# Row maxima of attention scores: copied out of PSUM by ScalarE, masked by GpSimd, reduced by VectorE; three smaller moves in the order of work

## The edit

A maximum round was read by VectorE alone: it added the causal mask to the two diagonal blocks while it copied them to SBUF, took the maximum of the third block from PSUM, and then the maxima of the masked copy. Now ScalarE copies all three blocks to SBUF, GpSimd masks the two diagonal blocks there in place, and VectorE takes all maxima with one reduction from SBUF. Besides, the rotation of the tail's projection (`QKt`) on VectorE stands before the routing work instead of behind it, the ranks of the routing (`RK`, `position`) stand at the end of a turn, the second value projection (`V1`) stands after the tail's maxima, and the second rotary addition on GpSimd stands behind the last mask.

```diff
-STEADY = [("PV1", 4), ("PV2", 4), ("X", 1), ("E0", 0), ("V0", 1), ("V1", 1), ("QK0", 1), ("UT0", 4), ("UT1", 4), ("QK1", 1),
-          ("KQt0", "1"), ("KQt1", "1"), ("E1", 0), ("XTt", "0"), ("ATt", "8"), ("UTt", "7"), ("PV0", 3),
-          ("AT", 4), ("RK", "12"), ("QKt", "0"), ("KQ0", 1), ("KQ1", 1), ("MT", 2), ("Vt", "0"), ("KQ2", 1), ("WO", 4),
-          ("WOt", "8")]
+STEADY = [("PV1", 4), ("PV2", 4), ("X", 1), ("E0", 0), ("V0", 1), ("QK0", 1), ("UT0", 4), ("UT1", 4), ("QK1", 1),
+          ("KQt0", "1"), ("KQt1", "1"), ("E1", 0), ("XTt", "0"), ("ATt", "8"), ("UTt", "7"), ("V1", 1), ("PV0", 3),
+          ("AT", 4), ("QKt", "0"), ("KQ0", 1), ("KQ1", 1), ("MT", 2), ("Vt", "0"), ("KQ2", 1), ("WO", 4),
+          ("WOt", "8"), ("RK", "12")]
...
 # TensorE, before it fills the next round
+                    elif last[0] == "M":
+                        pe.wait_ge(copied_apart, JG * b + int(last[1]) + 1)
                     else:
-                        pe.wait_ge(r_emptied, 4 * b + 1 + ("M0", "M1", "M2", "T").index(last))
+                        pe.wait_ge(r_emptied, b + 1)
...
 # TensorE, behind maxs_tail (was behind V0)
+                if t.pre is not None:
+                    project("V1", t.pre, xnT, w_qkv, 1, slice(2 * D, 3 * D + NE))
...
 # ScalarE: round 0 at the start of a turn, 1 behind weights 0, 2 behind weights 1
+            def copy_apart(b, j):
+                if j or b:
+                    act.wait_ge(capped_read, JG * b + j)
+                act.wait_ge(r_filled, RND[f"M{j}", b] + 1)
+                act.activation(capped[:], R[:, :, 0:3 * P], ACT.Copy).then_inc(copied_apart, 1)
...
 # GpSimd: round 0 before causal 0, 1 before rope_add 0, 2 before rope_add 1 (and behind causal 1 and the tails' copy)
+            def cap(b, j):
+                pool.wait_ge(copied_apart, JG * b + j + 1)
+                for at in (0, 2 * P):
+                    x = capped[:, :, at:at + P]
+                    pool.affine_select(x, x, [[0, GH], [-1, P]], ALU.is_ge, BIG, base=0, channel_multiplier=1).then_inc(capped_set, 1)
...
 # VectorE
-            def reduce_max(b, j):
-                dve.wait_ge(r_filled, RND[f"M{j}", b] + 1)
+            def reduce_capped(b, j):
                 if j == 0 and b:
                     dve.wait_ge(g_filled[bank("MT", b - 1)], nth("MT", b - 1))
-                x = nm[:, :, 0:HEADS].rearrange("p k (j h) -> p h k j", h=GH)[:, :, :, j]
-                x1 = nm1[:].rearrange("p (j h) -> p h j", h=GH)[:, :, j]
-                blocks = R[:, :, 0:3 * P].rearrange("p h (r k) -> p h r k", k=P)
-                if j or b:
-                    dve.wait_ge(capped_read, JG * b + j)
-                dve.tensor_tensor(capped[:], blocks[:, :, 0:3:2, :],
-                                  masks[:].rearrange("p (a b k) -> p a b k", a=1, b=1).broadcast_to([P, GH, 2, P]), ALU.add).then_inc(capped_set, 1)
-                dve.tensor_reduce(x1, blocks[:, :, 1, :], AX.X, ALU.max, negate=True).then_inc(r_emptied, 1)
-                dve.wait_ge(capped_set, JG * b + j + 1)
-                dve.tensor_reduce(x, capped[:], AX.X, ALU.max, negate=True).then_inc(capped_read, 1)
+                dve.wait_ge(capped_set, 2 * (JG * b + j + 1))
+                dve.tensor_reduce(nm[:, :, in_slots(j)].rearrange("p r h -> p h r"), capped[:].rearrange("p h (r k) -> p h r k", k=P),
+                                  AX.X, ALU.max, negate=True).then_inc(capped_read, 1)
...
 # VectorE, behind the tail's maxima (was the last but two of a turn); position(...) went the other way, to the end
+                if t.tail[0] is not None:
+                    g = t.tail[0]
+                    if g:
+                        dve.wait_ge(rrt_ready, g)
+                    rotate("QKt", g, 2, ropeAt[:], ropeBt[:])
```

More of the change, by code:

```diff
@@ L256, in attention @@
         identb = sb("identb", [P, P], BF16)
-        masks = sb("masks_f", [P, P])
         tmask_f = sb("tmask_f", [P, TL])
-        capped = sb("capped", [P, GH, 2, P])
+        capped = sb("capped", [P, GH, 3 * P])
         tmask = sb("tmask", [P, TL], BF16)
@@ L287, in attention @@
         V = [sb(f"V{i}", [P, 2, HEADS, HD + 1]) for i in range(4)]
-        nm = sb("nm", [P, 2, HEADS + GH])
-        nm1 = sb("nm1", [P, HEADS])
+        nm = sb("nm", [P, 3, HEADS + GH])
         mT = sb("mT", [HEADS + GH, 2, 2 * P], F32R)
@@ L336, in attention @@
         r_filled, r_emptied = sem("r_filled"), sem("r_emptied")
-        capped_set, capped_read = sem("capped_set"), sem("capped_read")
+        copied_apart, capped_set, capped_read = sem("copied_apart"), sem("capped_set"), sem("capped_read")
         steps = sem("steps")
@@ L361, in attention @@
         first = ((w_emb, "w_emb"), (base, "base"), (biasb, "biasb"), (ident, "ident"))
-        loads = ((w_r, "w_r"), (w_oT, "w_oT"), (w_qkv, "w_qkv"), (cosw, "cosw"), (sinw, "sinw"), (masks, "masks"), (tmask_f, "tmask"), (slots, "slots"))
+        loads = ((w_r, "w_r"), (w_oT, "w_oT"), (w_qkv, "w_qkv"), (cosw, "cosw"), (sinw, "sinw"), (tmask_f, "tmask"), (slots, "slots"))
         later = ((w_o, "w_o"), (K.before, "before"), (K.consts, "rconsts"))
@@ L679, in _ @@
                     project("V0", t.pre, xnT, w_qkv, 0, slice(2 * D, 3 * D + NE))
-                    project("V1", t.pre, xnT, w_qkv, 1, slice(2 * D, 3 * D + NE))
                     project("QK0", t.pre, xnT, w_qkv, 0, slice(0, 2 * D))
@@ L726, in _ @@
                     turn_tokens("ATt", t.tail[8], attt, 1)
-                if t.tail[12] is not None and not t.hurried:
-                    rank(t.tail[12])
                 if t.tail[0] is not None:
@@ L739, in _ @@
                     for k in range(2):
-                        mm = pe.transpose(g[0:HEADS + GH, tok(k)], nm[:, k, :], ident[:])
+                        mm = pe.transpose(g[0:HEADS + GH, tok(k)], nm[:, 2 * k, :], ident[:])
                     filled("MT", t.mid, mm)
@@ L752, in _ @@
                     project("WOt", t.tail[8], atttT, w_o, 0, slice(0, DV))
+                if t.tail[12] is not None and not t.hurried:
+                    rank(t.tail[12])
         @block.scalar
@@ L799, in _ @@
             for t in map(Turn, range(TURNS)):
+                if t.mid is not None:
+                    copy_apart(t.mid, 0)
                 if t.fin is not None:
@@ L809, in _ @@
                     weights(t.at, 0)
+                if t.mid is not None:
+                    copy_apart(t.mid, 1)
                 if t.pre is not None:
                     copy_values("V0", t.pre, 0)
-                    copy_values("V1", t.pre, 1)
                 if t.at is not None:
                     weights(t.at, 1)
+                if t.mid is not None:
+                    copy_apart(t.mid, 2)
                 if t.tail[1] is not None:
@@ L832, in _ @@
                     copy_tokens("ATt", t.tail[8], atttT, 1)
+                if t.pre is not None:
+                    copy_values("V1", t.pre, 1)
                 if t.at is not None:
@@ L947, in _ @@
                     root(LN2T, t.tail[9], 1)
+                if t.mid is not None:
+                    cap(t.mid, 0)
                 send(t.t, 0)
@@ L954, in _ @@
                     root_stdt(0)
+                if t.mid is not None:
+                    cap(t.mid, 1)
                 if t.pre is not None:
@@ L960, in _ @@
                 if t.pre is not None:
-                    rope_add(t.pre, 1)
                     b = t.pre
@@ L966, in _ @@
                     pool.tensor_copy(HX[b % 3][:, :, :, 2 * P:S], HXt[:, :, :, b % 4, :].bitcast(F32)).then_inc(tails_copied, 1)
+                if t.mid is not None:
+                    cap(t.mid, 2)
+                if t.pre is not None:
+                    rope_add(t.pre, 1)
                 if t.new is not None:
@@ L1030, in emptied, with in_slots @@
                 ins.then_inc(g_emptied[bank(use, i)], 1)
-            def reduce_max(b, j):
-                dve.wait_ge(r_filled, RND[f"M{j}", b] + 1)
+            def in_slots(j):
+                return slice(GH * j, GH * j + GH)
+            def reduce_capped(b, j):
                 if j == 0 and b:
                     dve.wait_ge(g_filled[bank("MT", b - 1)], nth("MT", b - 1))
-                x = nm[:, :, 0:HEADS].rearrange("p k (j h) -> p h k j", h=GH)[:, :, :, j]
-                x1 = nm1[:].rearrange("p (j h) -> p h j", h=GH)[:, :, j]
-                blocks = R[:, :, 0:3 * P].rearrange("p h (r k) -> p h r k", k=P)
-                if j or b:
-                    dve.wait_ge(capped_read, JG * b + j)
-                dve.tensor_tensor(capped[:], blocks[:, :, 0:3:2, :],
-                                  masks[:].rearrange("p (a b k) -> p a b k", a=1, b=1).broadcast_to([P, GH, 2, P]), ALU.add).then_inc(capped_set, 1)
-                dve.tensor_reduce(x1, blocks[:, :, 1, :], AX.X, ALU.max, negate=True).then_inc(r_emptied, 1)
-                dve.wait_ge(capped_set, JG * b + j + 1)
```

(41 more changed lines are left out.)

## What the kernel has to compute

```python
h = _L0_tok_ref(x, W, b, cls_token, pos_embed)             # patches @ W, + positions
h = jnp.concatenate([h, txt], axis=1)                      # 32 x 274 x 192
...
q = rope(X @ Wq + bq); k = rope(X @ Wk + bk); v = X @ Wv + bv    # X = layernorm(h)
scores = jnp.einsum('bqhd,bkhd->bhqk', qh, kh) / jnp.sqrt(jnp.float32(hd))
scores = jnp.where(causal[None, None, :, :], scores, -jnp.inf)
weights = jax.nn.softmax(scores, axis=-1)                  # needs the maximum of each row
out = jnp.einsum('bhqk,bkhd->bqhd', weights, vh).reshape(B, S, D)
h = h + out @ Wo + bo
...
h = h + ffn(layernorm(h))                                  # 4 common and 4 unique experts, routed
```

## Where the time went without the edit

| | before |
|---|---|
| median of 3 runs | 1395.73 us (1392.85 to 1410.3) |
| profiled execution: time, span | 1403.45 us, 1401.7 us |
| busy in the span: TensorE, VectorE, ScalarE, GpSimd | 84%, 70%, 40%, 47% |
| busy from 270 to 470 us: TensorE, VectorE, ScalarE, GpSimd | 173.82, 170.14, 84.35, 95.10 of 200 us |
| busy from 470 to 670 us: the same | 176.45, 170.25, 83.76, 100.11 of 200 us |
| busy from 1000 to 1200 us (experts): the same | 166.30, 100.28, 81.65, 93.51 of 200 us |

### One profiled run, no edit

The page is one execution under the profiler, slowest core; times in us unless marked ns, Lnnn a source line. Parts: engine busy times, 40 slices in busy tenths (PEclk is TensorE's granted clock), DMA queues, the critical chain, the costliest instruction groups (busy, mean ns, idle before and its releaser), DMA issues. The chain is left out here.

```text
span 1401.7 us, 33145 instructions
## 1 busy us (share of the span) xinstructions
PE 1172.1 (84%) x12334; PEld 989.9 (71%) x12334; DVE 975.7 (70%) x2211; ACT 565.7 (40%) x1039; POOL 658.2 (47%) x1097
## 2 busy tenths in 40 slices
PE   6788888888988988888889887638998768989983
PEld 5667767666767767766767665538998767989983
DVE  3777887887898887898887887567975323445432
ACT  1235434434434433533534432323553423545540
POOL 2243343344544544445445543435426463654564
PEclk8899999999999999999999996759998988999997
DMA  6101211212322322222232221386766464776640
GB/s 192 39 21 40 74 38 43 76 54 77 106 71 77 107 69 76 84 92 77 76 100 74 71 68 56 103 314 236 256 227 194 143 199 144 258 234 236 215 167 25
DMA packets 85141, 168.64 MB, mean 120 GB/s; under 512 B 17119, under 2 KB 58470, under 8 KB 84977
## 3 DMA queue, kind: packets, MB, share of 16 engines
q1 hardware_dynamic: 71312, 140.47, 31.4%
q0 software_dynamic: 13664, 26.00, 5.2%
HBM read 124.00 MB, written 45.45 MB: 121 GB/s over the span
## 5 line engine op out<-in xcount | busy, mean ns | idle before, releaser
L1864 ACT ACTIVATE Gl<-h_ps,W 128x256 f32<-128x256 f32 x264 | 116.4, 474 | 232.3 <-PE h_ps L1774 177.7
L782 ACT ACTIVATE PT<-round_banks 128x1752 f32<-128x1752 f32 x96 | 156.1, 1626 | 117.8 <-PE round_banks L618 117.6
L1774 PE MATMUL h_ps<-XH,Wh 128*128 128x256 f32 x528 | 155.8, 310 | 50.1 <-issue 26.4
L1785 PE MATMUL y_ps<-W,Gl 128*128 128x192 f32 x1056 | 189.5, 335 | 0.9 <-issue 0.7
L1785 PEld LDWEIGHTS y_ps<-W,Gl 128*128 128x128 f32 x1056 | 179.6, 197 | 1.6 <-issue 1.6
L915 POOL TENSOR_SCALAR_AFFINE_SELECT PT<-PT 128x512 f32<-128x512 f32 x192 | 119.2, 646 | 103.2 <-ACT PT L782 102.5
L528 PE MATMUL gen<-w_emb,xT 128*128 128x192 f32 (+1 forms) x768 | 156.3, 359 | 7.9 <-DMA ident<-in_ident_dram 7.9
L1774 PEld LDWEIGHTS h_ps<-XH,Wh 128*128 128x128 f32 x528 | 107.4, 203 | 56.8 <-issue 37.6
L1674 POOL DMA_INDIRECT out_dram<-Y,sid x76 | 82.1, 1081 | 138.6 <-DVE Y L1957 119.9
L1933 DVE TENSOR_TENSOR Wl<-W,Wh 128x768 fp32r<-128x768 f32 x88 | 84.2, 958 | 90.4 <-issue 54.9
L1774 PE MATMUL h_ps<-XH,Wl 128*128 128x256 f32 x528 | 145.7, 295 | 0.0
(11 more groups left out here) (276 smaller groups left out, 2520.2 us busy)
## 6 DMA issues: line engine op xcount, KB each, us to landing
W<-in_experts_dram SPq DMA_DIRECT2D x44, 771.0 KB
W<-in_experts_dram SPq DMA_DIRECT2D x44, 672.0 KB
xT<-in_xT_dram SPq DMA_DIRECT2D x32, 591.0 KB, 5.5
X<-sorted_d SPq DMA_DIRECT2D x35, 386.0 KB
stage<-rows_d SPq DMA_DIRECT2D x64, 192.0 KB
rows_d<-h SPq DMA_DIRECT2D x32, 192.0 KB
out_dram<-h SPq DMA_DIRECT2D x32, 192.0 KB
rows_d<-xn SPq DMA_DIRECT2D x32, 192.0 KB
```

The costliest lines, as they stand in the source:

```text
L782: act.activation(PT[(JG * b + j) % 2][:], R[:, :, 0:438], ACT.Exp, scale=SCALE).then_inc(exps, 1)
L1774: mm = pe.matmul(h_ps[f % 3][:, 0:ROWS], w[t.par][:, cols], x, start=(k == 0), stop=(k == len(products) - 1))
L1785: mm = pe.matmul(y_ps[t.par][:, k * D:(k + 1) * D], Gl[t.par][:, f, k * P:(k + 1) * P], W[t.i][:, W2O + f * D:W2O + (f + 1) * D], start=(f ...
L1864: act.activation(Gl[t.par][:, f, :], h_ps[f % 3][:, 0:ROWS], ACT.Gelu, bias=W[t.i][:, B1O + f:B1O + f + 1]).then_inc(g_ready, 1)
```

## Expected

The prediction took TensorE, busy for 87% of an attention turn, to bound the kernel, its waits setting the turn: 1396 us minus 67 us of waits plus 22 us gave about 1351; it predicted 1352 us, 8 chances in 10 for 1322 to 1394.

## Measured

New time over old: 1.0127, so slower.

The changed kernel is slower, by less than 2%: 1412.31 us (median of 10 runs, 1401.52 to 1423.91) against 1394.73 us for the kernel before in the same comparison, a ratio of 1.0127 (95% interval 1.0087 to 1.0167). The profiled execution took 1424.44 us with a span of 1422.6 us. It is 21 us over the profiled execution of before, where the medians differ by 17.6 us; some executions of either kernel are slower than the others, and the one profiled for the change is among these.

The account below looks back on a forecast made before the run.

Parts of the forecast that it names:

- the sum: Attention part: TensorE's waits set the turn; 1396 - 67 + 22 = about 1351 us.
- both waits should mostly vanish: Attention part: TensorE's waits for VectorE to free score banks and for the tail rotation mostly go, minus 67 us.
- The wait for the tail's rotation: Tail projection waiting for the tail rotation: 2.7 us each, about 19 us for the 7 later groups, mostly to vanish.
- The wait for the score banks: TensorE waiting for VectorE to release shared score banks: 1.5 us a turn, about 48 us over 32 turns, mostly to vanish.
- The sizes: Each maximum round: ScalarE copy 1.4 us, masks 1.3 us, VectorE reduction about 1.8 us; VectorE 4 us a turn less.
- The price put on the longer way to the transposed maxima: Last round's copy, masks and reduction take 4.5 us against 3.1; charged 0.7 us a turn, 22 us.
- The strongest way to the other side: Longer maxima chain, rotary addition behind last mask: 86 us more TensorE waiting, about 1425 us; slower by over 2% given 0.10.

## Review

### Why the prediction was wrong

The forecast was 1352 us (1322 to 1394), from 1396 us by taking away 67 us of TensorE's waits and giving 22 us back. Measured were 1412.31 us, 1.0127 of before.

**The main cause is TensorE's clock.** Up to the memset that begins the expert part, TensorE ran the same 9716 matmuls in both kernels. Its idle time fell from 144.8 to 132.3 us, but the matmuls took 810.5 us instead of 777.6, so that the attention part ended 20.3 us later (942.7 us instead of 922.4). Of the busy time 179.6 us lay at 1.2 GHz instead of 117.1; half of the difference is 31 us, an estimate of its price. The granted clock from 60 to 880 us fell from 0.94 to 0.91. In the four turns read closely the clock fell at three pauses of 1.8 to 2.3 us, twice for 10.2 us; from 60 to 830 us eleven low stretches of the changed kernel lasted 10.2 us, where none of the kernel before was longer than 6.8 us.

The number that shows the cause: with two or three useless matmuls put before each of these waits, and no wait taken away, the granted clock was 0.96, TensorE's own matmuls took 760.0 us, and the kernel took 0.9926 of the kernel before (0.9878 to 0.9974) instead of 1.0127. In the one profiled execution of each, the attention part ended 30.2 us earlier (912.5 us instead of 942.7), more than the loss of 20.3 us. The Trainium skill, page "TensorE: Matmul & The Clock Gate", section "A second HAM failure mode: psum-queue depth-cycling", tells of a kernel whose TensorE is idle for moments between groups of matmuls while it cycles through PSUM, so that its clock swings and throughput goes down; this trace agrees, with falls to 0.50 behind waits for PSUM banks of 1.8 and 1.9 us.

**The step that failed: the sum counts only TensorE's waits.** The prediction took the waits to set the turn and put a change of TensorE's busy time at nothing; it gave no reason why that time should stay. It rose by 32.9 us, and the idle time fell by 12.5 us where the sum had 45 us.

**The step that failed with it: "both waits should mostly vanish", 67 us.** The wait for the tail's rotation did vanish (13.4 us to none in 600 us). The wait for the score banks was only halved, 34.2 to 17.1 us. I took the bank to be free when ScalarE had copied it, and overlooked that the copy goes to one SBUF buffer which VectorE must have reduced before the next copy: ScalarE waited 48.0 us for VectorE in those 600 us. With two buffers TensorE's wait for the copy fell to 1.9 us and the attention part ended 26.9 us earlier, at a granted clock of 0.90: most of that, 19.0 us, was idle time. So the one buffer is the source of one of the three pauses, and without it the loss of the attention part went away although the clock did not recover: TensorE's busy time stayed 25.0 us over that of the kernel before, and its idle time was 31.5 us under. How the whole time changed with two buffers is not settled by its four runs.

**Waits that the forecast did not have.** The ranks of the routing, moved to the end of a turn, keep VectorE from emptying the output projection's bank, and TensorE's third value round waits for it, 9.0 us in 5 times. With the ranks put back the kernel took 1.0010 of the kernel before (0.9945 to 1.0075) instead of 1.0127, so this move is a good part of the loss. That pause was then replaced by one of 10.5 us for the ranks' own bank, with shorter falls of the clock behind it; why is not shown. The wait for the tail's division, now behind the tail's rotation on VectorE, grew from 6.0 to 13.1 us, and one for the second rotary addition came, 6.8 us. In all, the waits that the trace lists for TensorE fell from 77.0 to 62.0 us in these 600 us.

**What was right.** The sizes: copy 1.45 us (forecast 1.4), two masks 1.28 (1.3), reduction 1.75 (1.8), VectorE 28.7 us less busy from 270 to 470 us, 3.8 us a turn (4). The price put on the longer way to the transposed maxima was too high for the full change (0.7 us a turn forecast; that wait was 3.9 us in 600 us instead of 2.6).

**The strongest way to the other side was half right.** It said 1425 us because of the longer way from the last round of scores to the transposed maxima, with the second rotary addition queued behind the last mask. In the change that way hardly costs: TensorE waited 3.9 us for the maxima and 6.8 us for the rotary addition in 600 us, not 2.7 us more in each turn. That the time came within 13 us of 1425 us has another cause, the clock. But the new maxima alone, with the other moves undone, took 1.07 of before (1.0573 to 1.0826), and there TensorE waited 28.7 us for the maxima, with the rotary addition ahead of the last mask. The order that I blamed may rather be what keeps the way short; the rotary addition was not moved by itself, so its share against that of the second value projection was only read from the timeline.

**The parts do not add up.** The new maxima alone took 1.0700 of the kernel before, the moves on TensorE and VectorE alone 1.0104 (0.9986 to 1.0221), both 1.0127, and the new maxima with all moves but that of the ranks 1.0010. So the moves other than the ranks' repair what the new maxima break; no run shows a gain of the moves by themselves.

### What to carry to other kernels

Where TensorE is the busy engine, a forecast from its waits has to look at the granted clock of short stretches as well: which pauses are followed by a fall, how long it lasts, and whether the change leaves as long a pause in another place, because one fall can cost more than the pause before it: 10.0 us of work at half clock cost about 5 us, an estimate, behind a pause of 1.94 us. The length of a pause alone did not tell which one it would be. A bank handed to a faster engine is free early only if that engine's own output buffer is free too; with three engines in a row, look at how many buffers stand between the first and the last. In a fixed rotation of PSUM banks a move of off-path work changes who waits for which bank, so list for every moved use whose bank the next uses inherit.

### What the runs showed of the hardware

Low stretches were not equally long. In the change TensorE stayed at 0.50 for 10.2 us with 10.01 us of them busy (635.7 to 645.9 us); in the kernel before a stretch of 3.4 us, all of it busy, ended with the clock back at 1.00 (644.5 to 647.9 us), and others there lasted 6.8 us. The work in them differs, score rounds and embedding in the first, projections in the second; what keeps the clock low for longer was not tested.

Pauses of one length were not all followed by a fall. In the change the clock fell at the pauses of 2.28 and 1.80 us that ended at 618.8 and 660.5 us, and stayed at 1.00 behind those of 2.28 and 1.80 us that ended at 507.2 and 439.1 us. A shorter one, 1.35 us up to 350.1 us, was followed by 10.2 us at 0.50 from 352.4 us on, all of it busy. With the added work that fits the pauses, the three falls left from 100 to 830 us each came some 2 us behind a pause of 1.3 us, the wait for the second rotary addition, which had got no added work.

Small operations on VectorE were slow while GpSimd masked: two operations on 8 elements took 1.11 us at 630.20 us with a mask running on GpSimd, and the two scalings behind them 1.37 us under the next mask, against 0.37 and 0.66 us in the turn after, where no mask ran beside the former and one only for part of the latter. The Trainium skill, page "SBUF — State Buffer", section "Who interferes with whom", says that VectorE and GpSimd share a pair of ports and that some VectorE operations block against GpSimd there. The rows fit, and the delay lies just ahead of the late reduction; no run isolates it.

The expert part, the same instructions in all kernels, took 479.3 and 479.9 us in the profiles of before and after and 491 to 504 us in the four profiles of a later occasion, more than most differences looked for here.
